# Eight buffers instead of two for the rows that the attention's output projection is added to

## The chip, the cores and the metric

The kernel runs on the 8 cores of one Trainium2 chip. Each core works on one of the 8 sequences (4096 rows of 1024 numbers), with no exchange between the cores. The time is that of the device in microseconds, of the slowest core; the three runs of the kernel before took 2789.4, 2793.51 and 2794.55 us, their median is 2793.51 us.

## The reference, cut to what matters

One layer with a modulated norm, an attention of linear kind and a quantized feed-forward part. In short:

```
mod = (silu(c) @ wmod) -> sa, ca, ga, sb, cb, gb
h = layernorm(x) * (1 + ca) + sa
z = causal_conv(h @ in_proj_w)          # 4 taps; values, gates, 32 scores
re, im = cumsum(p * poly * cos(phi)), cumsum(p * poly * sin(phi)), over cumsum(p)
y = (rms-normed re, im) @ W * silu(gate)
x = x + ga * (y @ out_proj_w)           # the sum that the change is about
h = layernorm(x) * (1 + cb) + sb
x = x + gb * ffn(h)                     # 1024 -> 4096 -> 1024, ternary weights
```

## The kernel before

The program has four parts in a row: a set-up (the modulation, the weights), the attention stage, the loading and quantizing of the feed-forward weights, and the feed-forward stage. The sum `x + ga * (...)` ends the attention stage; its result goes to a DRAM tensor `xmid`, from which the feed-forward stage reads.

The attention stage works on tiles of 512 rows, 8 in all (`NT`), and each tile in 8 steps of 128 channels (`oc` 0 to 7). A global counter `g` runs over all steps, and each engine has its own list over `g`, written out by hand: `a_sync`, `a_gpsimd`, `a_vector`, `a_scalar`, `a_tensor`. The steps are pipelined: in step `g` VectorE scans step `g` (L638), convolves `g+2` (L604) and forms the phase of `g+1` (L593); ScalarE computes the sines of `g+1` (L772 to L778), the phase of `g+2` (L785), copies the projections of `g+3` (L750 to L757) and squares `g` (L800, L803); TensorE does the work of `g-1` first (`ap_w`, whose part L938 waits for the squares), then the gate convolution of `g+2` (L906), the projections of `g+3` (L887, L898). In steps `oc` 2 and 3 ScalarE also takes the statistics of the next tile's rows (L717, L720, rows in `x_sb`), and in step `oc` 4 VectorE normalizes them.

The tail of tile `t` lies in the steps of tile `t+1`. In its steps `oc` 3 and 4 the output projection is computed: a tile's result is cut into eight halves `q` = 0 to 7 of 128 rows by 512 columns. TensorE makes one half with 8 matmuls (`ap_o`, L965) into the PSUM buffer `psX[q % 2]`; in each of the two steps it makes two halves ahead of its gate projection (L898) and two behind. VectorE adds the half of the input `x` that lies in `xr[q % 2]` (`av_res`, L672, in place), two halves after the scan and two at the end of the step. SyncE loads that half from `x` (`a_xload`, L433) and stores the sum to `xmid` (`a_store`, L439). There are two buffers `xr`, so the load of half `q` waits for the store of half `q-2` to land:

```
n = 8 * t + q
if n >= 2:
    e.wait_ge(d_st[q % 2], 16 * (n // 2))
```

SyncE's queue works in order. In step `g` it issues, at `oc` 0, the loads of the next tile's rows (`x_sb`, L462) and of the decay table (L468); in each step the load of a diagonal weight block `dg` for step `g+3` (L445), which waits for the gate convolution of two steps before it; and in steps `oc` 3 and 4 the loads and stores of the halves in turn. The first thing after the attention stage, on SyncE (`wq_sync`, L1073 to L1076) and on GpSimd (`b_gpsimd`, L1226 to L1228), is a wait until all sums are made and stored; then the feed-forward weights are loaded.

Of the kernel before, what the change touches and what calls it, by code (L numbers as in the profile page):

```python
# [7 lines left out]
F32 = mybir.dt.float32  # L8
# [27 lines left out]
def build_nc(L=4096):  # L36
# [3 lines left out]
    NT = L // T  # L40
# [35 lines left out]
    xmid = nc.dram_tensor("xmid", [L, D], F32, kind="Internal").ap()  # L76
    rowsd = nc.dram_tensor("rowsd", [4, D], F32, kind="Internal").ap()
    ap = {k: v.ap() for k, v in dram.items()}

    with contextlib.ExitStack() as S0:  # L80
        def sb(name, shape, dtype=F32, stack=S0):
            return stack.enter_context(nc.sbuf_tensor(name, list(shape), dtype))

        def sem(name):
            return S0.enter_context(nc.semaphore(name))
# [211 lines left out]
        with contextlib.ExitStack() as SA:  # L297

            sel_sb = sb("sel_sb", (K, 8 * 128), F32, SA)
            mask = sb("mask", (128, 8 * SL), BF16, SA)  # L300
            xr = [sb(f"xr{i}", (128, 512), F32, SA) for i in range(2)]
            logtw_t = sb("logtw", (K, T), F32, SA)
            h_bf = [sb(f"hbf{i}", (128, T), BF16, SA) for i in range(8)]
            xn_bf = [sb(f"xnbf{s}", (128, D), BF16, SA) for s in range(4)]
# [27 lines left out]
            psX = [SA.enter_context(nc.psum_tensor(f"psX{i}", [128, T], F32))  # L332
                   for i in range(2)]
# [13 lines left out]
            d_sel = sem("d_sel")  # L347
            d_win = sem("d_win")
            d_tw = sem("d_tw")
            d_xr = [sem("d_xr0"), sem("d_xr1")]  # L350
            d_st = [sem("d_st0"), sem("d_st1")]
            a_st = sem("a_st")
            v_xn = sem("v_xn")
            p_t = sem("p_t")
# [33 lines left out]
            p_op = sem("p_op")  # L388
# [36 lines left out]
            def half(t, q):  # L425
                return sub_rows(t, q // 2), slice((q % 2) * 512, (q % 2) * 512 + 512)

            def a_xload(e, t, q):
                rows, cols = half(t, q)
                n = 8 * t + q  # L430
                if n >= 2:
                    e.wait_ge(d_st[q % 2], 16 * (n // 2))
                e.dma_start(out=xr[q % 2][:], in_=ap["x"][rows, cols]) \  # L433
                    .then_inc(d_xr[q % 2], 16)

            def a_store(e, t, q):
                rows, cols = half(t, q)
                e.wait_ge(v_res, 8 * t + q + 1)
                e.dma_start(out=xmid[rows, cols], in_=xr[q % 2][:]) \  # L439
                    .then_inc(d_st[q % 2], 16)  # L440

            def a_diag(e, G):
                if G >= 2:
                    e.wait_ge(p_gc, G - 1)
                e.dma_start(out=dg_sb[G % 2][:],  # L445
                            in_=ap["gdiag"][:, (G % 8) * 512:(G % 8 + 1) * 512]) \
                    .then_inc(d_dg[G % 2], 16)

            def a_sync(e):
                e.wait_ge(pre_v, 1)  # L450
                a_diag(e, 0)
                a_diag(e, 1)
                for g in range(-3, NG + 5):
                    t, oc = divmod(g, 8)
                    if g == -3 or (oc == 0 and t + 1 < NT and t >= 0):
                        tn = t + 1
                        if tn:
                            e.wait_ge(v_xn, tn)
                        for s in range(4):
                            if tn == 0:  # L460
                                break
                            e.dma_start(out=x_sb[s][:],  # L462
                                        in_=ap["x"][tn * T + s * 128:
                                                    tn * T + (s + 1) * 128, :]) \
                                .then_inc(d_x[s], 16)
                        if tn:
                            e.wait_ge(v_pw, tn)
                        e.dma_start(out=logtw_t[:],  # L468
                                    in_=ap["iotaD"][:, tn * T:(tn + 1) * T]) \
                            .then_inc(d_tw, 16)  # L470
                    if 2 <= g + 3 < NG:
                        a_diag(e, g + 3)
                    if oc in (3, 4) and 1 <= t <= NT:
                        for q in range(4 * (oc - 3), 4 * (oc - 2)):
                            a_xload(e, t - 1, q)
                            if q:
                                a_store(e, t - 1, q - 1)
                        if oc == 4:
                            a_store(e, t - 1, 7)


            def ag_halo(e, G):
# [183 lines left out]
                                op=ALU.mult).then_inc(v_u, 1)  # L666

            def av_res(e, t, q):
                n = 8 * t + q
                e.wait_ge(d_xr[q % 2], 16 * (n // 2 + 1))  # L670
                e.wait_ge(p_op, n + 1)
                e.tensor_tensor(out=xr[q % 2][:], in0=xr[q % 2][:], in1=psX[q % 2][:],  # L672
                                op=ALU.add).then_inc(v_res, 1)

            def a_vector(e):
                for g in range(-3, NG + 5):
# [17 lines left out]
                    if tail and oc in (3, 4):  # L694
                        for q in range(4 * (oc - 3), 4 * (oc - 3) + 2):
                            av_res(e, t - 1, q)
# [11 lines left out]
                    if tail and oc in (3, 4):  # L708
                        for q in range(4 * (oc - 3) + 2, 4 * (oc - 3) + 4):
                            av_res(e, t - 1, q)  # L710
# [290 lines left out]
        with contextlib.ExitStack() as SB:  # L1001
# [58 lines left out]
            def wq_src(c):  # L1060
                name = WGT[c // 16][1]
                c = c % 16
                if name == "w1T":
                    return ap[name][(c // 2) * 128:(c // 2 + 1) * 128,
                                    (c % 2) * 2048:(c % 2 + 1) * 2048]
                return ap[name][c * 256:(c + 1) * 256, :] \
                    .rearrange("(a p) n -> p a n", p=128)
# [3 lines left out]

            def wq_sync(e):
                e.wait_ge(v_res, 8 * NT)  # L1073
                e.wait_ge(d_st[0], 64 * NT)
                e.wait_ge(d_st[1], 64 * NT)
                e.wait_ge(g_car, NG)  # L1076
                for c in range(32):
                    if c >= 2:
                        e.wait_ge(wq_cast, c - 1)
                        e.wait_ge(wq_red, c - 1)  # L1080
                    dst = wst[c % 2][:]
                    if c >= 16:
                        dst = dst.rearrange("p (a n) -> p a n", a=2)
                    e.dma_start(out=dst, in_=wq_src(c)).then_inc(d_wst[c % 2], 16)
# [98 lines left out]
            def bg_front(e, u):  # L1183
                x = xs[u % NXS]
                c = cB[u % 4]
                e.wait_ge(v_bn, u + 1)
                e.tensor_scalar(out=col(c, 2), in0=col(c, 1), scalar1=EPS,
                                scalar2=None, op0=ALU.add)
                e.drain()
                rsqrt_pool(e, c, 3, 2, 4, 5)  # L1190
                e.drain().then_inc(g_rs, 1)
                e.wait_ge(v_h, u + 1)
                e.tensor_tensor(out=x[:], in0=x[:], in1=b2gbB[:], op=ALU.add) \
                    .then_inc(g_x, 1)
                e.wait_ge(a_sq1, u + 1)
                e.tensor_scalar(out=col(c, 11), in0=col(c, 10), scalar1=1.0 / D,
                                scalar2=EPS, op0=ALU.mult, op1=ALU.add)
                e.drain()
                rsqrt_pool(e, c, 12, 11, 4, 5)
                e.wait_ge(v_q1, u + 1)  # L1200
                e.drain()
                e.tensor_scalar(out=col(c, 13), in0=col(c, 7), scalar1=col(c, 12),
                                scalar2=col(smallc, 0), op0=ALU.mult, op1=ALU.mult)
                e.drain().then_inc(g_al, 1)
# [19 lines left out]

            def b_gpsimd(e):
                e.wait_ge(v_res, 8 * NT)  # L1226
                e.wait_ge(d_st[0], 64 * NT)
                e.wait_ge(d_st[1], 64 * NT)  # L1228
                for i, dst in enumerate((sbB, cb1B, gb_bf, b2gbB)):
                    e.dma_start(out=dst[:], in_=rowsd[i:i + 1, :].broadcast_to([128, D])) \  # L1230
                        .then_inc(d_b1, 16)
                e.dma_start(out=b1B[:], in_=ap["b1"].broadcast_to([128, FF])) \
                    .then_inc(d_b1, 16)
                e.dma_start(out=ones_f[:], in_=ap["ones_f"]).then_inc(d_b1, 16)
                e.wait_ge(d_b1, 96)
                e.wait_ge(wq_sc, 2)
                bg_front(e, 0)
                for i in range(NU):
                    if i + 1 < NU:
                        bg_front(e, i + 1)  # L1240
                    bg_back(e, i)
# [243 lines left out]
            with nc.Block() as block:  # L1485
                @block.sync
                def _(e):
                    setup_sync(e)
                    prep_sync(e)
                    a_sync(e)  # L1490
                    wq_sync(e)
                    b_sync(e)
# [152 lines left out]
```

## Time and profile before

| | |
|---|---|
| median of 3 runs | 2793.51 us |
| the profiled execution | 2790.67 us |
| span of its slowest core (core 3) | 2788.8 us |
| spans of cores 0 to 7 | 2788.7, 2779.6, 2769.2, 2788.8, 2780.2, 2774.5, 2778.5, 2764.1 us |
| mean granted TensorE clock, cores 0 to 7 | 0.871, 0.877, 0.877, 0.871, 0.873, 0.872, 0.873, 0.877 |
| busy on core 3: TensorE, VectorE, ScalarE, GpSimd | 2114.9, 2058.6, 1559.8, 504.5 us |
| attention stage on core 3, about | 400 to 1672 us |

A span runs from the first to the last instruction of a core; the time of an execution is a little more than the longest span. Times in the rows further down are microseconds from the span's start. A granted clock of 1.00 is the full 2.4 GHz of TensorE, 0.50 is 1.2 GHz. The profile merges instructions of one line that follow each other: "x16" after a TensorE row are the 16 matmuls of two halves. In brackets stands the idle time of the engine ahead of an instruction, and what ended it.

### The profile page before, as it was taken

The numbers are of one execution on the slowest core, as the hardware profiler recorded it, in microseconds if no ns is written. First come the engines' busy times: TensorE is split into PE (matmuls) and PEld (weight loads), VectorE is DVE, ScalarE is ACT, GpSimd is POOL, SyncE is SP. The second block draws the span as 40 slices with busy tenths as digits, with TensorE's granted clock in tenths as the row PEclk, the third lists the DMA queues.
The fourth block names the chain that finished last, engine by engine and source line by source line (L and its number), as shares of the span: only waits on it lengthen the run. The fifth ranks groups of instructions, "written<-read, shape, count | busy, mean of one in ns | idle before, by whom it ended". The sixth has DMA issues, their size and how long they took to land.

```text
span 2788.8 us, 30727 instructions; the slowest of 8 cores (2764.1 to 2788.8 us)
## 1 busy us (share of the span) xinstructions
PE 2114.9 (76%) x8490; PEld 911.5 (33%) x8490; DVE 2058.6 (74%) x2345; ACT 1559.8 (56%) x1678; POOL 504.5 (18%) x1242
## 2 busy tenths in 40 slices
PE   5937678676787877878868650018999999999998
PEld 0212333233333333333323220003444444444443
DVE  0248798897888978889789724987777777777773
ACT  0048897786887878868688503454333333333331
POOL 0000100000100000000000000014444444444441
PEclk9868898898898988989979775558999999999999
DMA  9810011102111011111200118712433333334342
GB/s 253 271 45 16 12 47 57 58 20 65 46 46 66 23 64 43 38 55 41 69 8 23 61 53 268 241 49 54 94 79 93 80 92 79 94 77 99 72 91 57
DMA packets 221383, 216.12 MB, mean 77 GB/s; under 512 B 172904, under 2 KB 173033, under 8 KB 216990
## 3 DMA queue, kind: packets, MB, share of 16 engines
q1 hardware_dynamic: 218158, 202.76, 25.5%
q0 software_dynamic: 3056, 11.40, 1.8%
q8 instruction: 70, 1.15, 0.2%
q14 instruction: 99, 0.81, 0.1%
HBM read 144.19 MB, written 33.57 MB: 64 GB/s over the span
## 4 chain that ended last, share of the span: by engine, by line
PE 43%; DVE 19%; ACT 13%; DMA 9%; DVEq 6%; issue 5%; SPq 2%; ACTq 2%; POOLq 0%; POOL 0%
PE psO L1466 16%; PE psH L1451 15%; DVE So L638 5%; DMA xmid<-xr 4%; DVE phi L593 3%; DVE SC L626 2%; ACT phi L785 2%; DVE cv L604 2%; DMA wst<-w1T 2%; PE psR L284 2%; PE psZg L906 2%; ACT SC L777 2%; DMA xr<-x 2%; PE psQ L938 2%; DVEq L615 2%
## 5 line engine op out<-in xcount | busy, mean ns | idle before, releaser
L1451 PE MATMUL psH<-w1q,q1f 128*128 128x512 bf16 x2048 | 453.3, 382 | 62.2 <-ACTq L1427 34.5
L1466 PE MATMUL psO<-w2q,q2f 128*128 128x512 bf16 x2048 | 450.2, 381 | 7.0 <-DMA q2f<-q2h 7.0
L1425 ACT ACTIVATE h_act<-psH 128x1024 bf16<-128x1024 f32 x128 | 131.1, 1024 | 534.5 <-DVEq L1347 529.4
L1451 PEld LDWEIGHTS psH<-w1q,q1f 128*128 128x128 bf16 x2048 | 201.4, 98 | 308.8 <-issue 71.2
L638 DVE TENSOR_TENSOR_SCAN So<-mask,psm 128x2063 bf16<-128x2063 bf16 x64 | 285.3, 4458 | 13.6 <-issue 13.4
L1466 PEld LDWEIGHTS psO<-w2q,q2f 128*128 128x128 bf16 x2048 | 201.2, 98 | 251.0 <-issue 11.4
L906 PE MATMUL psZg<-zg,dg 128*128 128x512 f32 x512 | 251.2, 635 | 12.8 <-POOLq L494 12.8
L490 POOL COPY zv<-halo 128x3 f32<-128x3 f32 x64 | 20.3, 317 | 1289.4 <-ACT zg L757 1289.4
L938 PE MATMUL psQ<-sq,gs_sb 128*32 128x512 bf16 x512 | 159.7, 468 | 104.3 <-ACT sq L803 104.3
L772 ACT ACTIVATE SC<-phi 128x2048 bf16<-128x2048 f32 x64 | 122.3, 1911 | 151.5 <-DVE phi L593 150.6
L1343 DVE SCALAR_TENSOR_TENSOR psH<-psH,cB,b1B 128x1024 f32<-128x1024 f32 x128 | 165.2, 1290 | 36.2 <-PE psH L1451 27.5
L593 DVE SCALAR_TENSOR_TENSOR phi<-cv,th_sb,phi 128x512 f32<-128x512 f32 x256 | 174.8, 743 | 1.9 <-issue 1.9
L1351 DVE TENSOR_REDUCE cB<-h_act 128x1 f32<-128x1024 bf16 x128 | 156.1, 1220 | 24.1 <-issue 24.1
L785 ACT ACTIVATE phi<-cv,th_sb 128x512 int32<-128x512 f32 x256 | 162.9, 709 | 0.0
L626 DVE TENSOR_TENSOR SC<-SC,g_bf 128x4096 bf16<-128x4096 bf16 x64 | 146.7, 2292 | 15.3 <-issue 15.3
L604 DVE SCALAR_TENSOR_TENSOR cv<-zv,wcv_sb,cv 128x512 f32<-128x512 f32 x192 | 143.9, 749 | 16.7 <-POOLq L494 6.8
L928 PE MATMUL psYa<-SC,bd_sb 128*128 128x256 bf16 x512 | 87.3, 328 | 85.2 <-DVE SC L642 85.2
L906 PEld LDWEIGHTS psZg<-zg,dg 128*128 128x128 f32 x512 | 98.4, 203 | 148.4 <-issue 148.4
L1428 ACT ACTIVATE junk<-h_act 128x1024 bf16<-128x1024 bf16 x128 | 135.3, 1057 | 13.1 <-issue 0.4
L1174 POOL TENSOR_SCALAR cB<-cB 128x1 f32<-128x1 f32 x192 | 133.8, 697 | 33.3 <-issue 33.3
L887 PE MATMUL psZv<-hbf,win 128*128 128x512 bf16 x512 | 128.0, 395 | 12.7 <-ACT cs L740 12.7
L965 PE MATMUL psX<-wout,gate 128*128 128x512 bf16 x512 | 120.7, 390 | 14.2 <-DVE xr L672 13.2
(180 smaller groups left out, 3382.2 us busy)
## 6 DMA issues: line engine op xcount, KB each, us to landing
wmh<-wmod SPq DMA_DIRECT2D x16, 1536.0 KB, 24.1
x_sb<-x SPq DMA_DIRECT2D x32, 512.0 KB, 6.6
dg<-gdiag SPq DMA_DIRECT2D x64, 256.0 KB, 2.8
xr<-x SPq DMA_DIRECT2D x64, 256.0 KB, 3.4
xmid<-xr SPq DMA_DIRECT2D x64, 256.0 KB, 3.5
wst<-w1T SPq DMA_DIRECT2D x16, 1024.0 KB, 6.0
wst<-w2T SPq DMA_DIRECT2D x16, 1024.0 KB, 6.0
x_sb<-xmid SPq DMA_DIRECT2D x32, 512.0 KB, 3.2
```

The lines of the kernel that those rows point to most:

```text
L593: i = e.scalar_tensor_tensor(out=phi[:, m * T:(m + 1) * T], in0=cv_sb[b][:], scalar=col(th_sb, oc * 4 + m), in1=phi[:, m * T:(m + 1) * T]. ...
L604: e.scalar_tensor_tensor(out=two(cv_sb[b][:]), in0=dei(zv_sb[b][:, d:d + T]), scalar=wcv_sb[:, oc * 4 + d:oc * 4 + d + 1], in1=two(cv_sb[b ...
L626: e.tensor_tensor(out=sc, in0=sc, in1=g_bf[b][:].unsqueeze(1).broadcast_to([128, 8, T]), op=ALU.mult)
L638: e.tensor_tensor_scan(out=So[b][:, 0:8 * SL - 1], data0=mask[:, 1:8 * SL], data1=psm[:, 1:8 * SL], initial=0.0, op0=ALU.mult, op1=ALU.add)
L785: i = e.activation(out=phi[:, m * T:(m + 1) * T].bitcast(I32), in_=cv_sb[b][:], func=AF.Copy, scale=col(th_sb, oc * 4 + m))
L906: i = e.matmul(psZg[:], dg_sb[G % 2][:, d * 128:(d + 1) * 128], zg_sb[G % 2][:, d:d + T], start=(d == 0), stop=(d == 3))
L938: i = e.matmul(psQ[0:K, :], gs_sb[:, oc * K:(oc + 1) * K], sq[:, k * T:(k + 1) * T], start=(oc == 0 and k == 0), stop=(oc == 7 and k == 7))
L1343: e.scalar_tensor_tensor(out=slot(u, p), in0=slot(u, p), scalar=col(cB[u % 4], 13), in1=b1B[:, p * D:(p + 1) * D], op0=ALU.mult, op1=ALU.add)
L1351: e.reduce_max(out=col(cB[u % 4], 28 + p), in_=h_act[:, p * D:(p + 1) * D], axis=AX, apply_absolute_value=True)
L1428: e.activation(out=junk[:], in_=h_act[:, p * D:(p + 1) * D], func=AF.Square, accum_out=col(cB[u % 4], 20 + p))
L1451: i = e.matmul(ph, q1f[:, fc * 128:(fc + 1) * 128], w1q[:, fc * FF + n0:fc * FF + n0 + 512], start=(fc == 0), stop=(fc == 7))
L1466: i = e.matmul(ph, q2f[:, fc * 128:(fc + 1) * 128], w2q[:, fc * D + nn * 512:fc * D + (nn + 1) * 512], start=(fc == 0), stop=(fc == 31))
```

## The change

There are eight buffers `xr` instead of two, each with its own two semaphores, one for each half of a tile. All eight loads of a tile's halves are issued together in step `oc` 1 of the next tile, behind that step's `dg` load; a load waits only for the store of the same half of the tile before. Steps `oc` 3 and 4 of SyncE's queue hold the stores alone, four each. The waits at the end of the stage test eight semaphores.

```diff
-            xr = [sb(f"xr{i}", (128, 512), F32, SA) for i in range(2)]
+            xr = [sb(f"xr{i}", (128, 512), F32, SA) for i in range(8)]
...
-            d_xr = [sem("d_xr0"), sem("d_xr1")]
-            d_st = [sem("d_st0"), sem("d_st1")]
+            d_xr = [sem(f"d_xr{i}") for i in range(8)]
+            d_st = [sem(f"d_st{i}") for i in range(8)]
...
             def a_xload(e, t, q):
                 rows, cols = half(t, q)
-                n = 8 * t + q
-                if n >= 2:
-                    e.wait_ge(d_st[q % 2], 16 * (n // 2))
-                e.dma_start(out=xr[q % 2][:], in_=ap["x"][rows, cols]) \
-                    .then_inc(d_xr[q % 2], 16)
+                if t:
+                    e.wait_ge(d_st[q], 16 * t)
+                e.dma_start(out=xr[q][:], in_=ap["x"][rows, cols]).then_inc(d_xr[q], 16)
 
             def a_store(e, t, q):
                 rows, cols = half(t, q)
                 e.wait_ge(v_res, 8 * t + q + 1)
-                e.dma_start(out=xmid[rows, cols], in_=xr[q % 2][:]) \
-                    .then_inc(d_st[q % 2], 16)
+                e.dma_start(out=xmid[rows, cols], in_=xr[q][:]).then_inc(d_st[q], 16)
...
+                    if oc == 1 and 1 <= t <= NT:
+                        for q in range(8):
+                            a_xload(e, t - 1, q)
                     if oc in (3, 4) and 1 <= t <= NT:
                         for q in range(4 * (oc - 3), 4 * (oc - 2)):
-                            a_xload(e, t - 1, q)
-                            if q:
-                                a_store(e, t - 1, q - 1)
-                        if oc == 4:
-                            a_store(e, t - 1, 7)
+                            a_store(e, t - 1, q)
...
             def av_res(e, t, q):
-                n = 8 * t + q
-                e.wait_ge(d_xr[q % 2], 16 * (n // 2 + 1))
-                e.wait_ge(p_op, n + 1)
-                e.tensor_tensor(out=xr[q % 2][:], in0=xr[q % 2][:], in1=psX[q % 2][:],
+                e.wait_ge(d_xr[q], 16 * (t + 1))
+                e.wait_ge(p_op, 8 * t + q + 1)
+                e.tensor_tensor(out=xr[q][:], in0=xr[q][:], in1=psX[q % 2][:],
                                 op=ALU.add).then_inc(v_res, 1)
...
                 e.wait_ge(v_res, 8 * NT)
-                e.wait_ge(d_st[0], 64 * NT)
-                e.wait_ge(d_st[1], 64 * NT)
+                for q in range(8):
+                    e.wait_ge(d_st[q], 16 * NT)
```

The last part is the same in `wq_sync` and in `b_gpsimd`.

## Rows read from the trace of the kernel before

**Rows 1.** Waits of VectorE, core 3, 340 to 1700 us: total, times, longest.

```profile
DVE xr L672 <- DMA xr<-x: 83.9, 28, 5.6
```

**Rows 2.** Span of core 0 with its clock; and waits ahead of L672 on core 0.

```profile
core 0: 2788.7 us, clock 0.871
...
  DMA xr<-x: 78.8, 26
```

**Rows 3.** Chain that ended last, core 3: start, duration, what.

```profile
818.29 3.58 DMA xmid<-xr
821.93 3.39 DMA xr<-x
```

**Rows 4.** VectorE in order of time, core 3, adds of tile 2.

```profile
814.73 0.69 DVE L672 TENSOR_TENSOR xr<-xr,psX 128x512 f32<-128x512 f32 x1 [1.38 <-PE psX L965]
816.46 0.69 DVE L672 TENSOR_TENSOR xr<-xr,psX 128x512 f32<-128x512 f32 x1 [1.04 <-PE psX L965]
...
825.48 0.69 DVE L672 TENSOR_TENSOR xr<-xr,psX 128x512 f32<-128x512 f32 x1 [3.40 <-DMA xr<-x]
...
840.95 1.28 DVE L672 TENSOR_TENSOR xr<-xr,psX 128x512 f32<-128x512 f32 x2
...
851.52 0.69 DVE L672 TENSOR_TENSOR xr<-xr,psX 128x512 f32<-128x512 f32 x1 [0.39 <-DMA xr<-x]
```

**Rows 5.** TensorE in order of time, core 3, projections of tile 2.

```profile
812.73 3.62 PE L965 MATMUL psX<-wout,gate 128*128 128x512 bf16 x16
...
817.91 3.62 PE L965 MATMUL psX<-wout,gate 128*128 128x512 bf16 x16
...
837.64 3.62 PE L965 MATMUL psX<-wout,gate 128*128 128x512 bf16 x16
```

**Rows 6.** ScalarE in order of time, core 3, around tile 2's adds.

```profile
825.67 1.89 ACT L803 ACTIVATE sq<-SC 128x2048 bf16<-128x2048 bf16 x1
...
855.06 1.91 ACT L772 ACTIVATE SC<-phi 128x2048 bf16<-128x2048 f32 x1 [7.73 <-DVE phi L593]
```

**Rows 7.** VectorE in order of time, core 3, adds of tile 5.

```profile
1377.85 1.28 DVE L672 TENSOR_TENSOR xr<-xr,psX 128x512 f32<-128x512 f32 x2
...
1389.99 0.69 DVE L672 TENSOR_TENSOR xr<-xr,psX 128x512 f32<-128x512 f32 x1 [1.67 <-DMA xr<-x]
```

**Rows 8.** TensorE in order of time, core 3, tile 5.

```profile
1373.32 3.62 PE L965 MATMUL psX<-wout,gate 128*128 128x512 bf16 x16
```

**Rows 9.** VectorE in order of time, core 3, adds of tile 6.

```profile
1541.17 0.69 DVE L672 TENSOR_TENSOR xr<-xr,psX 128x512 f32<-128x512 f32 x1 [3.33 <-DMA xr<-x]
...
1556.67 1.28 DVE L672 TENSOR_TENSOR xr<-xr,psX 128x512 f32<-128x512 f32 x2
...
1567.50 0.69 DVE L672 TENSOR_TENSOR xr<-xr,psX 128x512 f32<-128x512 f32 x1 [3.32 <-DMA xr<-x]
```

**Rows 10.** TensorE in order of time, core 3, tiles 6 and 7.

```profile
1531.20 3.61 PE L965 MATMUL psX<-wout,gate 128*128 128x512 bf16 x16 [0.71 <-DVE xr L672]
...
1557.50 5.30 PE L965 MATMUL psX<-wout,gate 128*128 128x512 bf16 x16 [2.39 <-DVE xr L672]
...
1657.40 3.47 PE L965 MATMUL psX<-wout,gate 128*128 128x512 bf16 x8 [3.09 <-DVE xr L672]
```

**Rows 11.** VectorE in order of time, core 3, adds of tile 7.

```profile
1638.78 0.69 DVE L672 TENSOR_TENSOR xr<-xr,psX 128x512 f32<-128x512 f32 x1 [1.04 <-PE psX L965]
...
1668.77 0.69 DVE L672 TENSOR_TENSOR xr<-xr,psX 128x512 f32<-128x512 f32 x1 [5.27 <-DMA xr<-x]
```

**Rows 12.** Busy times, core 3, by stretch; after POOL the granted clock.

```profile
1640.00:1645.00 5.00, 2.68 (x13) 1.10 (x12) 0.69 (x1) 0.00 (x0) 0.00 (x0) 1.00 0.33 105
```

**Rows 13.** SP's queue in order of time, core 3, before tile 2's adds.

```profile
747.95 0.33 SPq L445 DMA_DIRECT2D dg<-gdiag  x1
...
765.05 0.33 SPq L445 DMA_DIRECT2D dg<-gdiag  x1
```

**Rows 14.** Loads of the next tile's rows (L462), core 3, 340 to 1600 us.

```profile
L462 SPq DMA_DIRECT2D x_sb<-x x24: 382/422/958, 354.1 to 1252.9; - x24
...
DMA to landing us min/median/max: 3.8/6.5/9.0
```

More of the change, by code:

```diff
@@ L1226, in b_gpsimd @@
                 e.wait_ge(v_res, 8 * NT)
-                e.wait_ge(d_st[0], 64 * NT)
-                e.wait_ge(d_st[1], 64 * NT)
+                for q in range(8):
+                    e.wait_ge(d_st[q], 16 * NT)
                 for i, dst in enumerate((sbB, cb1B, gb_bf, b2gbB)):
```

## Prediction, made before the changed kernel was run

> **What bounds the kernel now.** I read the views in this order: the waits of VectorE in the attention stage (340 to 1700 us), the chain that ended last around one tile's tail, then VectorE, TensorE, ScalarE and SyncE in order of time there. VectorE is that stage's busiest engine, and its costliest wait is L672, the add of a projected half row block to the input rows in `xr`: 83.9 us over 28 of its 64 calls wait for the load of `xr` [rows 1]. Core 0, which ends with core 3, waits 78.8 us in 26 calls [rows 2]. The chain shows the reason: with two buffers a store (3.58 us) has to land before the next load (3.39 us) goes out, and VectorE waits for both [rows 3]. I call the eight adds of a tile q0 to q7; q0 to q3 lie in step oc 3, q4 to q7 in step oc 4 of the next tile.
>
> **The change, and what each part costs.** It removes every wait of a load for a store of the same tile. The sum is not 83.9 us, as an add has a second condition: its projection must be finished on TensorE. Two rows fix that price. TensorE's pair of groups from 812.73 us [rows 5] releases the adds at 814.73 and 816.46 us [rows 4]: an add can start 2.00 us after its pair's first matmul, the second one 3.73 us after it, at the full clock.
>
> *Tiles 0 to 5, worked on tile 2.* The pair of q2 and q3 starts at 817.91 us [rows 5], so q3 could start at 821.64 instead of 825.48 us [rows 4]: VectorE enters step oc 4 earlier by 3.84 us. q4 then would be reached at 840.95 - 3.84 = 837.11 us, but the pair of q4 and q5 starts only at 837.64 us [rows 5], and nothing on VectorE sets that start: TensorE first waits for ScalarE's square L803 that ends at 825.67 + 1.89 = 827.56 us [rows 6], and that comes after ScalarE's statistics of the next tile, before VectorE's late adds matter. So q5 starts at 837.64 + 3.73 = 841.37 instead of 840.95 + 0.60 = 841.55 us (0.60 us is the distance of two adds back to back): 0.18 us are kept, 3.66 us become a wait for TensorE. The last add, q7, waited 0.39 us for its load [rows 4]; that goes too, since its projection is long done. Tile 2 gives 0.57 us. What is gained there is kept, because ScalarE's next sine waits 7.73 us for VectorE [rows 6] and the following steps hang on it. Tile 5 by the same steps: q5 could start at 1373.32 + 3.73 = 1377.05 [rows 8] instead of 1377.85 + 0.60 = 1378.45 us, 1.40 us, and q7 loses its wait of 1.67 us [rows 7]: 3.07 us. The mean of the two, 1.82 us, for six tiles: **11 us**. Bounds: nothing at all, or the full shift of step oc 3 (3.84 us six times, 23 us) were TensorE no obstacle.
>
> *Tile 6.* Its adds fall where the next tile's statistics are gone. The pair of q2 and q3 starts at 1531.20 us [rows 10], so q3 starts at 1534.93 instead of 1541.17 us [rows 9]: 6.24 us. The pair of q4 and q5 had been done before VectorE came for it, so the shift is kept here: q4 at 1556.67 - 6.24 = 1550.43 us. The pair of q6 and q7 had waited 2.39 us for the add q4 and started 0.83 us after that add's start [rows 9, 10], so it starts at 1551.26 us, and q7 3.73 us later at 1554.99 instead of 1567.50 us: 12.5 us. That pair took 5.30 us where others take 3.62 us, at a lower clock; with these 1.68 us lost again it is 10.8 us. I take **12 us**.
>
> *Tile 7.* Nothing lies beside its adds. q1 starts at 1638.78 us and q7 at 1668.77 us [rows 11], with one store and one load to each of six steps. Without them TensorE sets the pace. A group takes 3.73 - 2.00 = 1.73 us, an add 0.69 us, so that the two PSUM buffers are never short: q7 starts at 1638.78 + 6 x 1.73 = 1649.2 us, 19.6 us earlier. At the half clock, as the last group showed with 3.47 us [rows 10], six groups would take 20.8 us, and 9.2 us would be left. I take the full clock and **20 us**, since TensorE was granted 1.00 (2.4 GHz) from 1640 to 1645 us [rows 12], just as the waits for the loads began, and it will now not stop between the groups.
>
> *Costs.* The eight loads go out in one piece on SP's queue in step oc 1, behind the `dg` load that was issued at 747.95 us [rows 13], that is 66 us before q0. SP issues them in some 3 us (eight by the 0.33 to 0.42 us of an issue [rows 13, 14]), and it has nothing else to do until its next issue at 765.05 us [rows 13]. Four loads of 512 KB, the same 2 MB, landed in 3.8 to 9.0 us each [rows 14]: the burst is through before the next `dg` load, so I cost it at nothing. The cover is those 17 us and the 66 us. The stores wait for the same adds as before; the first `dg` load of oc 4 now stands behind the store of q3 instead of q2, and q3 itself is earlier. A load waits for the store of the same half of the tile before, made six steps earlier. SP and GpSimd test eight semaphores instead of two at the end of the stage: no row shows such a test alone; between nothing and an issue's 0.33 us each it is 0 to 2 us once, and I take nothing, since the last store has to land meanwhile. The feed-forward stage is not touched and moves as a whole.
>
> *Sum.* 11 + 12 + 20 = 43 us on core 3. The time is that of the slowest core, and core 0 is level with core 3 (2788.7 against 2788.8 us) with 0.94 of its wait [rows 1, 2]: 41 us. The profiled execution took 2790.67 us, so it becomes 2749.7 us; it lies 2.8 us below the median of the runs, 2793.5 us, and the same 41 us give 2752.5 us there. I predict 2752 us.
>
> **The rivals.**
> (a) *All of the wait comes back.* TensorE's pairs would be pulled forward with VectorE. Then core 0 gives 78.8 us: 2715 us. For it speaks only that the load ends the wait last in 28 calls [rows 1]; against it the start of the pair at 837.64 us, which hangs on ScalarE [rows 5, 6]. The Trainium skill (Perfetto Trace Analysis, Identifying Performance Opportunities) says that the same gap repeating on the engine that should be saturated can mean too few buffers. By that rule alone the whole gap would be the gain and the result 2715 us; the rows agree on the cause and not on the size.
> (b) *TensorE takes nearly everything.* The six inner tiles give nothing, tile 6 gives 10.8 us and tile 7 at the half clock 9.2 us: 20 us, 2773 us. For it: five of six inner tiles could look like tile 2, and a clock of one half was seen in that stretch.
> (c) *Slower: the burst delays `dg`.* The place is step oc 1 to oc 2 on the one queue of SP: if the eight loads were still draining when the following `dg` load is issued, 17 us later, TensorE's gate convolution (L906) would wait. It decides only from a lateness beyond the slack between that issue at 765.05 us [rows 13] and its use a few us before q0's pair of 812.73 us [rows 5], so roughly 40 us. For a loss it must cost each of eight tiles over 5.4 us beyond it; with 9 us each it is 2793.5 - 43 + 72 = 2823 us. Against it stand the 9.0 us at most of [rows 14].
> By the Trainium skill (DMA: Bandwidth & Descriptors, Queues, rings and completion order) each DMA engine consumes its descriptors in ring order, which is this rival's mechanism; no row here shows a `dg` load behind such a burst.
> (d) *The loads don't come early*, as SP works in order and might stand elsewhere: 2793.5 us. The issue at 747.95 us speaks against it.
>
> **How the numbers follow.** The forecast has 0.78, (a) 0.05, (b) 0.12, (c) 0.03, (d) 0.02. The range reaches down to 2736 us (inner tiles 23 us, tile 6 12.5 us and tile 7 19.6 us are 55 us on core 3, so 2738 us, and 2 us for the spread of the runs) and up to 2768 us (tile 7 at the half clock leaves 11 + 12 + 9 = 32 us on core 3 and by the factor 0.94 30 us on core 0, so 2763 us; half of the inner tiles' 11 us gone too adds 5 us). Faster, same and slower by over 0.2% (5.6 us, about what a measurement of this kernel can tell) are 0.95, 0.02 and 0.03.
>
> **What would show it.** In the changed kernel's profile: no wait of L672 for a load; its wait for TensorE grown from 14 calls to most q2 to q5, with about 2 to 4 us more at q4 and q5 of the inner tiles; q0 to q7 of tile 7 in some 14 us; the stage's end at about 1625 us and the cores closer together. The prediction is wrong if the inner tiles give over 4 us each (then TensorE's start hangs on VectorE after all) or under zero, if TensorE's groups in tile 7 take 3.4 us, or if L906 waits for `dg`.

## The result and the profile after

| | before | after |
|---|---|---|
| median of the runs | 2793.5 us | 2752.8 us (4 runs, 2750.2 to 2754.9) |
| ratio, 95% interval | | 0.9859, 0.9842 to 0.9875 |
| span of the slowest core | 2788.8 us (core 3) | 2748.3 us (core 3) |
| core 0's span | 2788.7 us | 2747.7 us |
| last add of the stage starts, core 3 | 1668.77 us | 1624.29 us |

The kernel became 41 us (1.4%) faster. Executions that the chip's second, slower state disturbed are left out of all medians and ratios here. Line numbers of the changed kernel are a few lower: the add is L667, the projection L960, the squares L795 and L798, the load L432, the store L437, the `dg` load L442 and the gate convolution L901.

The waits of VectorE from 340 to 1700 us (total, times, longest) hold one row for the add, and none for its load. The second fence is the row for TensorE in the same view before the change:

```profile
DVE xr L667 <- PE psX L960: 57.4, 45, 3.8
```

```profile
DVE xr L672 <- PE psX L965: 19.6, 14, 3.8
```

Before, the loads had cost 83.9 us in 28 calls [rows 1] on this core, and TensorE 19.6 us in 14. TensorE now ends the wait in 45 calls and costs 57.4 us, which is 37.8 us more. This is the view in which nearly half of the old wait is to be seen: it was not saved, it changed its name.

VectorE in order of time, the adds of tile 2, for comparison with [rows 4]; a row with x2 is two adds back to back:

```profile
807.83 0.69 DVE L667 TENSOR_TENSOR xr<-xr,psX 128x512 f32<-128x512 f32 x1 [0.36 <-PE psX L960]
809.56 0.69 DVE L667 TENSOR_TENSOR xr<-xr,psX 128x512 f32<-128x512 f32 x1 [1.04 <-PE psX L960]
...
813.01 0.69 DVE L667 TENSOR_TENSOR xr<-xr,psX 128x512 f32<-128x512 f32 x1 [0.33 <-PE psX L960]
814.74 0.69 DVE L667 TENSOR_TENSOR xr<-xr,psX 128x512 f32<-128x512 f32 x1 [1.04 <-PE psX L960]
...
832.73 0.69 DVE L667 TENSOR_TENSOR xr<-xr,psX 128x512 f32<-128x512 f32 x1 [2.44 <-PE psX L960]
834.46 0.69 DVE L667 TENSOR_TENSOR xr<-xr,psX 128x512 f32<-128x512 f32 x1 [1.04 <-PE psX L960]
...
843.40 1.27 DVE L667 TENSOR_TENSOR xr<-xr,psX 128x512 f32<-128x512 f32 x2
```

TensorE there (compare [rows 5]), and ScalarE (compare [rows 6]):

```profile
811.01 3.62 PE L960 MATMUL psX<-wout,gate 128*128 128x512 bf16 x16
...
820.82 3.30 PE L933 MATMUL psQ<-sq,gs_sb 128*32 128x512 bf16 x8 [4.42 <-ACT sq L798]
...
830.74 3.62 PE L960 MATMUL psX<-wout,gate 128*128 128x512 bf16 x16
```

```profile
818.78 1.89 ACT L798 ACTIVATE sq<-SC 128x2048 bf16<-128x2048 bf16 x1
...
847.53 1.91 ACT L767 ACTIVATE SC<-phi 128x2048 bf16<-128x2048 f32 x1 [7.11 <-DVE phi L589]
```

From q0 to q3 the tile now needs 6.91 us against 10.75 us before (814.73 to 825.48), which is 3.84 us less. From q3 to q4 it needs 17.99 against 15.47 us, 2.52 us more: 2.44 us is a wait for TensorE's pair from 830.74 us, and TensorE itself had stood for 4.42 us, until ScalarE's squares ended at 820.67 us. From q0 to q7 (two adds back to back are 0.60 us apart) tile 2 takes 36.17 against 36.79 us.

Tile 6, adds on VectorE and pairs on TensorE, for [rows 9] and [rows 10]:

```profile
1521.75 0.69 DVE L667 TENSOR_TENSOR xr<-xr,psX 128x512 f32<-128x512 f32 x1 [0.24 <-PE psX L960]
...
1537.26 1.28 DVE L667 TENSOR_TENSOR xr<-xr,psX 128x512 f32<-128x512 f32 x2
...
1541.81 0.69 DVE L667 TENSOR_TENSOR xr<-xr,psX 128x512 f32<-128x512 f32 x1 [0.24 <-PE psX L960]
```

```profile
1538.09 3.61 PE L960 MATMUL psX<-wout,gate 128*128 128x512 bf16 x16 [1.11 <-DVE xr L667]
...
1607.50 16.68 PE L960 MATMUL psX<-wout,gate 128*128 128x512 bf16 x64 [0.94 <-DVE gate L661]
```

The second TensorE row is the whole of tile 7: eight groups in one run, where five separate runs had stood. Its adds, for [rows 11]:

```profile
1611.18 0.69 DVE L667 TENSOR_TENSOR xr<-xr,psX 128x512 f32<-128x512 f32 x1 [3.83 <-PE psX L960]
1613.93 0.69 DVE L667 TENSOR_TENSOR xr<-xr,psX 128x512 f32<-128x512 f32 x1 [2.06 <-PE psX L960]
1615.66 0.69 DVE L667 TENSOR_TENSOR xr<-xr,psX 128x512 f32<-128x512 f32 x1 [1.04 <-PE psX L960]
...
1624.29 0.69 DVE L667 TENSOR_TENSOR xr<-xr,psX 128x512 f32<-128x512 f32 x1 [1.04 <-PE psX L960]
```

The stretches, for [rows 12] (the granted clock stands after POOL's busy time):

```profile
1610.00:1615.00 5.00, 5.00 (x18) 2.00 (x17) 1.37 (x2) 0.00 (x0) 0.00 (x0) 0.70 0.14 52
1615.00:1620.00 5.00, 5.00 (x25) 2.27 (x24) 2.06 (x3) 0.00 (x0) 0.00 (x0) 1.00 0.42 157
1620.00:1625.00 5.00, 4.19 (x20) 1.67 (x18) 2.06 (x3) 0.00 (x0) 0.00 (x0) 1.00 0.42 161
```

And SP's queue before tile 2's adds, for [rows 13]: the burst is one row.

```profile
741.90 5.26 SPq L432 DMA_DIRECT2D xr<-x  x8
759.14 20.62 SPq L442 DMA_DIRECT2D dg<-gdiag  x2
```

To compare runs tile by tile, I took the time from the start of q0 to the start of q7, before minus after, so that it doesn't matter what came earlier. In us, tiles 0 to 7:

```
                          t0    t1    t2    t3    t4    t5    t6    t7
after, core 3            2.1   3.6   0.6   2.3   2.1   3.2  12.5  18.6
after, mean of 8 cores   2.4   1.3   0.8   1.5   1.1   1.1  12.9  15.8
```

The eight of core 3 sum to 45.0 us, and its last add comes 44.5 us earlier. Core 3 was one of the two slowest cores of that execution before: its inner tiles took 233.5 us together, those of the eight cores 222.5 to 233.5 us. In the changed kernel the cores are nearly alike, 217.2 to 222.2 us. So a part of what core 3 gained in the inner tiles is what it had been behind the others, and the mean of the cores is the safer measure of the edit.

The span of core 3 shrank by 40.5 us only. The other 4.0 us went behind the attention stage: from the end of the last add to the start of the last |w| reduction over the loaded weights core 3 needs 153.5 us where it needed 149.2 us.

### The profile page after: what moved, and what is told of

It reads as the page before. It is cut to its first block, busy times and chain, and to the rows that moved or that the text cites. A ratio compares the mean times of both kernels' runs of the same rounds, so it can differ in the third digit from the quotient of the medians.

```text
span 2748.3 us, 30733 instructions; the slowest of 8 cores (2740.0 to 2748.3 us)
## 1 busy us (share of the span) xinstructions
PE 2110.6 (77%) x8490; PEld 911.7 (33%) x8490; DVE 2059.0 (75%) x2345; ACT 1559.6 (57%) x1678; POOL 504.2 (18%) x1242
## 3 DMA queue, kind: packets, MB, share of 16 engines
q8 instruction: 70, 1.15, 0.2%
## 4 chain that ended last, share of the span: by engine, by line
PE 48%; DVE 18%; ACT 15%; DVEq 6%; issue 5%; DMA 4%; SPq 2%; ACTq 2%; POOLq 0%; POOL 0%
PE psO L1461 16%; PE psH L1446 16%; DVE So L634 4%; DVE phi L589 3%; PE psX L960 3%; PE psZg L901 3%; ACT phi L780 2%; DMA wst<-w1T 2%; PE psQ L933 2%; PE psR L284 2%; DVE SC L622 2%; PE psZv L882 2%; ACT sq L798 2%; ACT SC L772 2%; DVEq L611 2%
## 5 line engine op out<-in xcount | busy, mean ns | idle before, releaser
L901 PE MATMUL psZg<-zg,dg 128*128 128x512 f32 x512 | 249.1, 630 | 12.8 <-POOLq L490 12.8
L901 PEld LDWEIGHTS psZg<-zg,dg 128*128 128x128 f32 x512 | 97.7, 202 | 146.7 <-issue 146.7
L1423 ACT ACTIVATE junk<-h_act 128x1024 bf16<-128x1024 bf16 x128 | 135.3, 1057 | 13.2 <-issue 0.4
L772 ACT ACTIVATE SC<-phi,halfpi 128x2048 bf16<-128x2048 f32 x64 | 128.1, 2002 | 4.7 <-issue 0.3
```

Source lines behind the costliest of these rows:

```text
L772: e.activation(out=SC[b][:, 0:MM_ * T], in_=phi[:], func=AF.Sin, scale=-TWOPI, bias=col(halfpi, 0)).then_inc(a_sc, 1)
L901: i = e.matmul(psZg[:], dg_sb[G % 2][:, d * 128:(d + 1) * 128], zg_sb[G % 2][:, d:d + T], start=(d == 0), stop=(d == 3))
```

## The experiments

The theory is that of the prediction: an add waits for the later of its load and its projection, and in the inner tiles the projection is late since TensorE waits for ScalarE's squares, which stand behind the next tile's statistics. All runs below are on the changed kernel unless it is said otherwise. Gains by tile are the mean of the 8 cores against the profiled execution of the kernel before:

```
                                     median      ratio (95%)             t0 to t5     t6     t7
after (change)                       2752.8   0.9859 (0.9842, 0.9875)       8.2     12.9   15.8
e1 eight buffers, loads in old place 2768.0   0.9892 (0.9835, 0.9948)       9.3      6.2   10.1
e2 four buffers                      2760.4   0.9863 (0.9818, 0.9909)       8.0     12.3   11.3
e3 change in tiles 0 to 5 only       2782.6   0.9942 (0.9907, 0.9977)       7.1     -0.2    0.0
e4 change in tiles 6 and 7 only      2763.3   0.9876 (0.9820, 0.9933)       1.3     12.9   16.3
e5 change, squares first             2713.9   0.9721 (0.9704, 0.9738)      45.6     12.8   15.6
e6 two buffers, squares first        2780.9   0.9951 (0.9919, 0.9983)       3.1      0.3   -2.0
e7 four buffers, squares first       2716.7   (no interval)                45.7     12.2   12.7
e8 burst in step oc 3                2756.7   0.9876 (0.9854, 0.9898)       8.0     12.9   16.0
e9 burst right ahead of dg           2754.3   0.9868 (0.9846, 0.9891)       8.2     12.9   16.1
```

The ratios are against runs of the kernel before on the same chip. Beside e1 to e4 two of those runs took 2814 and 2816 us, and there the ratios lie 0.002 below the ratios of the medians (for e3 that one is 0.9962). The columns by tile are steadier than the medians: in the mean of the cores, what is the same by the theory came out equal within 1.3 us in the inner tiles and 2.0 us in tile 7. A single core is not as steady: core 3 took 10.3 us less in the inner tiles of e4, where nothing was changed, than in the execution before.

**Where the gain lies: e3 and e4.** A table in the kernel gives each half its buffer; the early loads are made for some tiles only.

```diff
-                    if oc == 1 and 1 <= t <= NT:
+                    if oc == 1 and 1 <= t <= NT and t - 1 < 6:     # e4: t - 1 >= 6
...
+                            if t - 1 < 6:                          # e4: t - 1 >= 6
                                 a_store(e, t - 1, q)
+                                continue
+                            a_xload(e, t - 1, q)
+                            if q:
+                                a_store(e, t - 1, q - 1)
```

> The change in tiles 0 to 5 alone; tiles 6 and 7 use two buffers with the loads at their old places. Theory: the inner tiles give 7 us in the mean of the cores and up to 13 us on core 3: 2781 to 2788 us. Rival (the whole wait of the inner tiles, 45 us on core 3, comes back): 2750 us. Rival (TensorE takes everything): 2794 us.

> The change in tiles 6 and 7 alone. Theory: tile 6 gives 12 to 13 us and tile 7 14 to 19 us, 27 to 32 us: 2762 to 2767 us. Together with the run for the inner tiles the gains should add up to the 41 us of the change within 3 us.

Measured: 2782.6 us for the inner tiles alone and 2763.3 us for the outer two, 10.6 and 29.9 us below the 2793.2 us that the kernel before took then. Their sum is 40.5 us, and the change as a whole gives 41. The rival that all of the inner wait comes back is out: it asked for 2750 us from e3. So is the one that TensorE takes everything: the runs of e3 behind its median took 2785.4 us at most, and those of the kernel before 2791.2 us at least. By tile e3 gives 7.1 us in the inner tiles, where e4, unchanged there, shows 1.3 us; some 6 us of it are the edit's.

**Early issue or more buffers: e1.** Eight buffers, each load at its old place in SyncE's list, ahead of the store of the half before:

```diff
-                    if oc == 1 and 1 <= t <= NT:
-                        for q in range(8):
-                            a_xload(e, t - 1, q)
                     if oc in (3, 4) and 1 <= t <= NT:
                         for q in range(4 * (oc - 3), 4 * (oc - 2)):
-                            a_store(e, t - 1, q)
+                            a_xload(e, t - 1, q)
+                            if q:
+                                a_store(e, t - 1, q - 1)
+                        if oc == 4:
+                            a_store(e, t - 1, 7)
```

> Eight buffers, but every load at its old place in SyncE's list, ahead of the store of the half before it. This takes the landing of the store out of the chain and leaves the load's own. Theory (an add waits for the later of load and projection): in the inner tiles a load now goes out right behind the store two halves before, lands some 3.4 us later and is in time for the projection, so the inner tiles keep what the change gives; in tile 7 an add follows the one two halves before by about 0.7 + 0.4 + 3.4 us, that is 2.3 us an add against 1.73 us, 3 to 6 us in all. About 2756 to 2762 us against some 2753 us of the change. Rival (the early issue is what counts): most of the 41 us is lost, 2775 us or more. Rival (the buffers alone count): 2753 us, level with the change.

It took 2768.0 us, 15 us behind the change and 6 us above the range I had given. The inner tiles were as expected: none lost more than 0.1 us against the change. Tile 7 lost 5.7 us, at the upper end of what I expected; tile 6 lost 6.7 us, which I had not expected at all. VectorE's adds of tile 6 (q0 to q3) and two of tile 7 in this run, core 3:

```profile
1516.34 1.28 DVE L668 TENSOR_TENSOR xr<-xr,psX 128x512 f32<-128x512 f32 x2
...
1521.20 0.69 DVE L668 TENSOR_TENSOR xr<-xr,psX 128x512 f32<-128x512 f32 x1 [1.15 <-DMA xr<-x]
1523.82 0.69 DVE L668 TENSOR_TENSOR xr<-xr,psX 128x512 f32<-128x512 f32 x1 [1.93 <-DMA xr<-x]
...
1626.85 0.69 DVE L668 TENSOR_TENSOR xr<-xr,psX 128x512 f32<-128x512 f32 x1 [3.40 <-DMA xr<-x]
...
1632.65 0.69 DVE L668 TENSOR_TENSOR xr<-xr,psX 128x512 f32<-128x512 f32 x1 [3.75 <-DMA xr<-x]
```

SP's queue beside the first two:

```profile
1517.09 0.33 SPq L437 DMA_DIRECT2D xmid<-xr  x1
1517.51 0.38 SPq L432 DMA_DIRECT2D xr<-x  x1
1517.98 0.41 SPq L437 DMA_DIRECT2D xmid<-xr  x1
1518.48 0.38 SPq L432 DMA_DIRECT2D xr<-x  x1
```

The load of q2 goes out at 1517.51 us, 1.2 us after the start of q0, and the add starts 3.7 us later, 4.9 us after q0. In an inner tile the projection holds q2 back until 5.2 us after q0 (807.83 to 813.01 us in the changed kernel), so the load is covered. In tile 6 VectorE comes for q2 at 1521.20 - 1.15 = 1520.05 us, 3.7 us after q0, and the wait that is left is the load's. I had put tile 6 with the inner tiles, though the prediction had found its projections early. So eight buffers alone bring all of the inner gain and 16.3 of the 28.7 us of tiles 6 and 7; the issue ahead of the stores brings the rest.

**How early, and how close to `dg`: e8 and e9.** In e8 the burst stands at the head of step oc 3; in e9 it stays in oc 1, but between the wait and the load of `dg`.

```diff
-                    if oc == 1 and 1 <= t <= NT:
+                    if oc == 3 and 1 <= t <= NT:
```

```diff
+                    if oc == 1 and 1 <= t <= NT:
+                        if g + 3 < NG:
+                            e.wait_ge(p_gc, g + 2)
+                        for q in range(8):
+                            a_xload(e, t - 1, q)
                     if 2 <= g + 3 < NG:
                         a_diag(e, g + 3)
-                    if oc == 1 and 1 <= t <= NT:
-                        for q in range(8):
-                            a_xload(e, t - 1, q)
```

> The changed kernel with the burst of eight loads two steps later, at the head of step oc 3 of SyncE's list, still ahead of all stores of the tile. Theory: what counts is that no load stands behind a store, and SyncE comes to oc 3 some 20 to 30 us before the add q0, so nothing is lost: within 3 us of the change, 2750 to 2756 us. Rival (the loads have to be out a step or two ahead): 2758 us or more, with waits of the adds for loads.

> The changed kernel with the burst directly ahead of the dg load of the same step oc 1, after the same wait, so that this dg load stands behind 2 MB on the queue. Theory: the dg load lands later than its usual 2.7 us, some 6 to 10 us after its issue, but its use is over 30 us away: within 3 us of the change, no wait of the gate convolution for dg. Rival (a burst ahead of dg holds TensorE up): 2760 us or more, with waits of the gate convolution.

By tile, both equal the change within 0.3 us. By the median e9 lies in its range, and e8 0.7 us above its own, short of the rival's 2758 us. In e8 no add waits for a load, though the burst goes out as late as this (SP's queue, core 1):

```profile
780.23 5.51 SPq L432 DMA_DIRECT2D xr<-x  x8
...
808.64 7.23 SPq L437 DMA_DIRECT2D xmid<-xr  x4
```

In e9 the `dg` load follows the burst directly (first fence, SP's queue of core 0), and the view of the tile `dg` gives the time of all its loads from issue to landing (second fence):

```profile
743.67 4.88 SPq L432 DMA_DIRECT2D xr<-x  x8
748.64 33.28 SPq L442 DMA_DIRECT2D dg<-gdiag  x3
```

```profile
DMA to landing us min/median/max: 2.7/3.0/7.9
```

In the changed kernel that row is 2.5/2.7/5.6 (core 3). The 7.9 us are those of the load issued at 748.64 us, right behind the burst. So a load behind 2 MB does land some us later. By the Trainium skill (DMA: Bandwidth & Descriptors, Queues, rings and completion order) the descriptors of one DMA engine are consumed in ring order, and this later landing agrees with it. But the gate convolution never waits for it, on any of the eight cores. The rival that the burst slows `dg` into the way of TensorE is out with room to spare. The medians, 2756.7 and 2754.3 us, are 1.5 to 4 us above the change's. In the profiled executions most of this lies outside the attention stage, in the loading of the weights, as the section on what was not expected shows.

**How many buffers: e2.** Buffer `q % 4`; loads of q0 to q3 in step oc 1, that of q+4 one place behind the store of q:

```diff
-                        for q in range(8):
+                        for q in range(4):
                             a_xload(e, t - 1, q)
...
                             a_store(e, t - 1, q)
+                            if 1 <= q <= 4:
+                                a_xload(e, t - 1, q + 3)
```

> Four buffers: loads of q0 to q3 in step oc 1, loads of q4 to q7 each behind the store four halves before. Theory: in tile 7 a buffer comes round after four adds of 1.73 us, 6.9 us, and store and load need about 2.5 + 3.4 us, so it just fits: within 3 us of the change, 2752 to 2757 us. Rival (it needs all eight, as the loads have to be issued ahead of the adds): 2760 us or more.

It took 2760.4 us, 3 us above what I had expected and just on the rival's side. Tiles 0 to 6 lose 0.6 us at most. Tile 7 loses 4.5 us, since there store and load in turn need more than the 6.9 us of four adds (VectorE and, in the second fence, the chain that ended last, both core 3):

```profile
1619.83 0.69 DVE L679 TENSOR_TENSOR xr<-xr,psX 128x512 f32<-128x512 f32 x1 [2.73 <-PE psX L972]
1623.62 0.69 DVE L679 TENSOR_TENSOR xr<-xr,psX 128x512 f32<-128x512 f32 x1 [3.10 <-DMA xr<-x]
```

```profile
1615.45 4.88 DMA xmid<-xr
...
1620.39 4.37 DMA xr<-x
```

The store of q3 and the load of q7 into its buffer need 9.3 us here, where I had put 2.5 + 3.4 us. In the median of the eight cores a store of tile 7 takes 4.8 us to land in this run and 2.6 us in the changed kernel, where no load is under way beside it. That SyncE holds a store back while it waits for another to land comes on top on some cores: the store of q3 went out 2.1 us after its add on core 5 and at once on core 3. The first row above shows the trap of this view once more: the profile names TensorE for q5, but the load of q5 landed at 1619.67 us, 0.2 us ahead of the add. Four buffers serve seven of eight tiles.

**Is it ScalarE's order that holds the projection? e5 and e6.** In steps oc 2 and 3 the squares go ahead of the next tile's statistics; in e6 the same in the kernel before, with two buffers.

```diff
-                    if oc in (2, 3) and 0 <= t and t + 1 < NT:
+                    stat = oc in (2, 3) and 0 <= t and t + 1 < NT
+                    if stat:
+                        aa_sq(e, g)
                         aa_stat(e, t + 1, 2 * (oc - 2))
                         aa_stat(e, t + 1, 2 * (oc - 2) + 1)
...
-                    if 0 <= g < NG:
+                    if 0 <= g < NG and not stat:
                         aa_sq(e, g)
```

> The changed kernel with ScalarE's order altered in steps oc 2 and 3: the squares (L795, L798) ahead of the next tile's statistics instead of behind them, so they end some 5 us earlier and TensorE's wait for them (4.42 us in tile 2) goes. Theory (the pair of q4 and q5 hangs on ScalarE and swallows the shift of step oc 3): the waits of the adds q4 and q5 for TensorE (2.44 and 1.04 us in tile 2) and a part of those of q0 to q3 go, 2 to 6 us in each of six tiles: 2720 to 2741 us against 2753 us. Rival (TensorE is late for another reason, its own work or its clock): within 3 us of the change, the waits of the adds as before.

> The kernel before, two buffers, with the same order of ScalarE. Theory: TensorE's late start was hidden behind the waits for the loads, so here the order gives only what is ahead of q0, 0 to 2 us in each of six tiles: 2782 to 2793 us, at most half of what the same edit gives on the changed kernel. Rival (the order of ScalarE is worth the same in both): the same gain here as there.

e5 took 2713.9 us, 39 us less than the change and 6 us below my range. The waits of the add on core 3 from 400 to 1500 us, which here are tiles 0 to 6:

```profile
DVE xr L667 <- PE psX L962: 1.6, 7, 0.2
```

ScalarE in order of time there, the squares and then the first statistic; and TensorE:

```profile
794.82 1.90 ACT L798 ACTIVATE sq<-SC 128x2048 bf16<-128x2048 bf16 x1
796.62 1.04 ACT L712 ACTIVATE xnbf<-x_sb 128x1024 bf16<-128x1024 f32 x1
```

```profile
798.78 1.90 PE L935 MATMUL psQ<-sq,gs_sb 128*32 128x512 bf16 x8
...
807.07 3.62 PE L962 MATMUL psX<-wout,gate 128*128 128x512 bf16 x16
```

TensorE no longer waits ahead of `psQ` here, and its pair of q4 and q5 starts at 807.07 us, 5.6 us ahead of VectorE's add q4 at 812.67 us. Nearly all waits of the adds for TensorE went there, so an inner tile gives 6.2 us more in the mean of six tiles and 8 cores (45.6 - 8.2 = 37.4 us), just above the 2 to 6 us that I had expected. In e6, with two buffers, the same order gave 11 us (2792.2 to 2780.9 us), 1 us beyond my range, and inside the adds of the six tiles 3.1 us together; most of the rest lies in the steps between the tiles' adds. The rival that the order is worth the same in both kernels is out: 11 against 39 us. The adds q2 and q3 still wait for their loads in e6:

```profile
814.34 0.69 DVE L672 TENSOR_TENSOR xr<-xr,psX 128x512 f32<-128x512 f32 x1 [3.02 <-DMA xr<-x]
819.35 0.69 DVE L672 TENSOR_TENSOR xr<-xr,psX 128x512 f32<-128x512 f32 x1 [4.31 <-DMA xr<-x]
```

Order alone 11 us, buffers alone 41 us, both 78 us: each of the two waits hid the other, and 26 us come only when both are gone. The rival that TensorE was late for its own work or clock is out.

**Four buffers with TensorE early: e7.** The edit of e2 and of e5 together.

> Four buffers and the squares first. Theory: level with eight buffers and the squares first within 3 us. Rival (with TensorE earlier, q4 to q7 need their loads sooner): 5 us or more behind it.

Its runs took 2716.5 and 2717.0 us against 2713.9 us for eight buffers; two are too few for an interval. Inner tiles are level (45.7 against 45.6 us), tile 7 loses 2.9 us, as four buffers had cost it 4.5 us in e2. So the theory holds by tile, and the rival, which put the loss at q4 to q7 of every tile, falls. The fastest version of the study is e5, 0.9721 of the kernel before.

## Why the prediction was right, point by point

The median was forecast at 2752 us and is 2752.8 us; the terms behind it did less well than the sum.

- *The add waits for the later of load and projection, 2.00 and 3.73 us after the pair's start.* The pair from 830.74 us releases adds at 832.73 and 834.46 us, 1.99 and 3.72 us. Shown, and e5 took the second condition away.
- *Tiles 0 to 5, 11 us.* Tile 2 was worked out as 0.57 us and measured 0.6 us, tile 5 3.07 and 3.2 us. The mean of the two was low for tiles that I had not worked: tile 1 gave 3.6 us. Core 3 gave 13.9 us in its six tiles, the mean core 8.2 us. How much of core 3's is the edit's stays open, as its inner tiles were the slowest of that execution and came out 10.3 us shorter in e4 without the edit.
- *The wait becomes one for TensorE.* 2.44 us at q4 of tile 2, where 2.53 us were worked out (839.64 against 837.11 us). That it hangs on ScalarE's squares was argued then and is shown by e5 and e6.
- *Tile 6, 12 us.* 12.5 us on core 3, 12.9 us in the mean: the pair of q6 and q7 ran at the full clock, 3.61 us.
- *Tile 7, 20 us.* The term was a little too large: 18.6 us on core 3. From q1 to q7 the six steps take 10.36 us, as worked out. But the second group still ran at the half clock, so q1 came 2.75 us after q0 and not 1.73 us, with a granted clock of 0.70 from 1610 to 1615 us. The start from q1 of the kernel before, whose clock had risen one group sooner, had left that out. Core 0, where all seven steps are of 1.73 us or so, took 12.2 us from q0 to q7, the other seven cores 13.1 or 13.2 us. The Trainium skill (TensorE: Matmul & The Clock Gate, HAM oscillation — how this bites in real kernels) describes a kernel in which waits for DMA between short bursts of matmuls end in a throttled clock; this case's rows agree: 3.47 us for the last group of the kernel before [rows 10], behind its wait of 3.09 us, and none like it in the unbroken run of 64 matmuls once the clock had risen.
- *Costs at nothing.* Right: no wait for `dg`, none of the adds for a load. SP took 5.3 us for the burst, not 3 us, with no effect.
- *The feed-forward stage moves as a whole.* This step failed. It became longer by 4.0 us on core 3 and by 1.6 us in the mean core (1119.7 to 1121.3 us from the last add's end), nearly all in the loading of the weights. In that loading the cores of the one execution before differ by more, from 147.3 to 153.7 us, so it is not shown that the change did it.
- *Core 0 as 0.94 of core 3.* This step failed too, and luck hid it. From its first to its last add core 0 gained 46.1 us and core 3 44.7 us, so the ratio of the waits for loads did not carry over to the gains. But core 0 came to its first add 5.1 us later than in the execution before, for a reason ahead of it that no run looked into, and lost nothing behind the stage: 41.0 us. Core 3, left at 40.5 us by the longer loading, came out the slowest by 0.6 us. So the sum met the median with the help of errors that cancel: the adds gave more than forecast on both cores, and the longer loading on core 3 and the later first add of core 0 took it away again.
- *The rivals.* (a) fell by e3, (b) by the clock and by e3, (c) by e9, (d) by SP's rows. By the Trainium skill (Perfetto Trace Analysis, Identifying Performance Opportunities) the same gap repeating on the engine that should be saturated can mean too few buffers, and that was the cause. The 2715 us come from counting the whole wait as gain. That figure is reached by e5, but only because a second wait was removed with the first.

## What to carry to other kernels

When an instruction waits for two things, the profile names only the later one. Before counting its wait as a gain, look up when the other was ready, and what that one in turn hangs on: here 38 of 84 us changed their name (57.4 against 19.6 us of waits for TensorE), and moving two squares on a third engine brought 39 us more, nearly as much as the buffers had. Work the gain out separately for each kind of place, as a tile in mid-pipeline, the last but one and the bare tail gave 1.4, 13 and 16 us for the same edit.

## What the runs showed that was not expected

**The weights loaded more slowly where the cores arrived closer together; the cause is open.** The weights' loading follows the attention stage. Its length in the mean of the 8 cores (from the end of the last add to the start of the last reduction), and how far apart the cores end the attention stage:

```
            before    e6    e4    e1    e5    e3    e7    e2    e9    e8  after
spread, us    22.9  22.8  16.5  10.9  10.5   9.1   9.0   8.3   8.1   7.4    5.9
loading, us  150.4 150.4 153.5 152.8 153.7 152.2 152.1 152.4 154.4 154.8  151.9
```

The two kernels with the widest spread load fastest, all others need 1.5 to 4.4 us more; among these there is no order, and the change itself is the least. Each column is one execution, and within the kernel before single cores already differ from 147.3 to 153.7 us. The change lets the cores converge: before it, cores 2 and 7, the first to end the stage (1647.2 and 1645.9 us), had waited 59.9 and 66.0 us for the loads, cores 0 and 3, the last (1665.2 and 1668.8 us), 78.8 and 83.9 us. Whether they pay for it here is not shown, as no run varied the spread alone.

The convergence is also a part of the gain. The last add of the mean core comes 34.8 us earlier (1657.6 to 1622.8 us), that of the last core 43.6 us (1668.8 to 1625.2 us), and the time is that of the slowest core.

**The landing of a 256 KB transfer depends on its company.** The issues by line in the page of the changed kernel, with the median from issue to landing last:

```profile
xr<-x SPq DMA_DIRECT2D x64, 256.0 KB, 6.1
xmid<-xr SPq DMA_DIRECT2D x64, 256.0 KB, 2.5
```

Before, the medians were 3.4 and 3.5 us. In the burst a load needs nearly twice as long, at no cost, while a store, no longer beside loads, lands 1.0 us sooner; in e2, where they meet again in tile 7, a store took 4.8 us in the median.
